# Q/K loop of a transformer layer: the second half's remainder on POOL instead of DVE

**Trace summary.** How to read it: one execution, slowest core, us unless ns; L and a number is a source line. 1 busy time by engine, 2 the same in 40 slices (tenths; PEclk the granted TensorE clock), 3 DMA queues, 4 the chain that set the end, 5 groups by cost and what they waited for, 6 DMA issues and landing times. The chain is left out here.

```text
span 1337.6 us, 24443 instructions
## 1 busy us (share of the span) xinstructions
PE 1217.0 (91%) x7334; PEld 718.3 (54%) x7334; DVE 1020.2 (76%) x1290; ACT 759.2 (57%) x1392; POOL 524.9 (39%) x528
## 2 busy tenths in 40 slices
PE   6787499999999999999999999988899999999997
PEld 5655233333333333333333333326698899899887
DVE  6499878888888888888888888814667557656852
ACT  6445127877777777777778787872413322411320
POOL 3522276666676666400000000003443554355443
PEclk9899659999999999999999999998999999999999
DMA  9245722223122312210112011007723533453322
GB/s 267 54 166 212 227 67 60 78 77 91 57 75 79 89 56 76 68 56 25 44 45 56 25 44 45 1 1 225 225 25 108 117 74 83 119 99 55 108 33 32
DMA packets 113802, 115.04 MB, mean 86 GB/s; under 512 B 39890, under 2 KB 87773, under 8 KB 113761
## 3 DMA queue, kind: packets, MB, share of 16 engines
q1 hardware_dynamic: 90672, 92.86, 23.0%
q0 software_dynamic: 23088, 21.66, 8.7%
HBM read 67.00 MB, written 68.44 MB: 101 GB/s over the span
## 5 line engine op out<-in xcount | busy, mean ns | idle before, releaser
L1139 DVE TENSOR_REDUCE mx<-psum 128x1 f32<-128x1024 f32 x512 | 606.4, 1221 | 74.7 <-PE psum L989 74.1
L1119 ACT ACTIVATE pt<-psum 128x512 f32<-128x512 f32 x1024 | 535.9, 602 | 134.4 <-PE psum L976 131.2
L989 PE MATMUL psum<-kst,qst 48*128 48x512 f32 x1024 | 405.6, 477 | 16.1 <-DVE mx L1139 14.3
L976 PE MATMUL psum<-qst,kst 50*128 50x512 f32 x1024 | 383.9, 453 | 34.3 <-ACT pt L1119 19.8
L976 PEld LDWEIGHTS psum<-qst,kst 50*128 50x128 f32 x1024 | 170.0, 186 | 324.1 <-ACT pt L1119 296.9
L947 POOL DMA_INDIRECT slot_rows<-stage,where x256 | 251.0, 981 | 102.5 <-issue 69.1
L1004 PE MATMUL psum<-pt,vgr 128*17 128x512 f32 x2048 | 273.8, 607 | 0.7 <-ACT pt L1119 0.7
L989 PEld LDWEIGHTS psum<-kst,qst 48*128 48x128 f32 x1024 | 171.9, 191 | 49.3 <-DVE mx L1139 36.1
L1321 POOL COPY turn<-heads 128x256 f32 (+1 forms) x32 | 18.2, 576 | 368.1 <-PEq L1402 349.3
L1445 PE MATMUL psum<-w_high,h_high 128*128 128x256 f32 x512 | 145.0, 283 | 0.0
L1445 PE MATMUL psum<-w_high,h_low 128*128 128x256 f32 x512 | 144.2, 282 | 0.0
(11 more groups left out here) (139 smaller groups left out, 1243.5 us busy)
## 6 DMA issues: line engine op xcount, KB each, us to landing
w<-in_W SPq DMA_DIRECT2D x16, 1024.0 KB, 6.5
qst<-q_parts SPq DMA_DIRECT2D x192, 64.0 KB
kst<-k_parts SPq DMA_DIRECT2D x192, 64.0 KB
rows<-slot_rows SPq DMA_DIRECT2D x8, 1060.0 KB, 5.7
q_parts<-parts SPq DMA_DIRECT2D x16, 512.0 KB, 3.0
k_parts<-parts SPq DMA_DIRECT2D x16, 512.0 KB, 2.8
vgr<-values SPq DMA_DIRECT2D x16, 272.0 KB, 3.0
stage<-xrow POOLq DMA_DIRECT2D x32, 132.5 KB, 2.6
```

The lines of the kernel that those rows point to most:

```text
L976: pe.matmul(ps[:, TB + BANK[("tile", u * HG + n)], :], kst[rows, par, j % HP, kt // 4, kt % 4 * P:(kt % 4 + 1) * P], qst[rows, par, half, ...
L989: last = pe.matmul(ps[:, SB + 2 * (slot_of(s) % 2) + half, :], qst[rows, par, qt // 4, j % HP, qt % 4 * P:(qt % 4 + 1) * P], kst[rows, par ...
L1119: act.activation(pt[:, u % 2, j, :], ps[:, TB + BANK[("tile", u * HG + n)], :], ACT.Exp, scale=SCALE).then_inc(exp_done, 1)
L1139: dve.tensor_reduce(mx[:, qt // 4, j, qt % 4:qt % 4 + 1], ps[:, SB + 2 * (slot_of(s) % 2):SB + 2 * (slot_of(s) % 2) + 2, :] .rearrange("p ...
```

**Timings so far.**

| what | value |
|---|---|
| time, median of 3 runs | 1337.84 us (1337.75 to 1339.88) |
| the profiled execution's own time | 1339.19 us |
| its span | 1337.6 us |
| PE busy | 1217.0 us (91%) |
| DVE busy | 1020.2 us (76%) |
| ACT busy | 759.2 us (57%) |
| POOL busy | 524.9 us (39%) |
| DVE busy from 74 to 134 us, the Q/K loop | 60.0 of 60.0 us |

**Reference program.**

```python
xn = _layernorm(x, axis=-1)
q, k, v = split(xn @ Wq + bq), split(xn @ Wk + bk), split(xn @ Wv + bv)
q, k = _rope(q), _rope(k)
inter = softmax(q @ k.T / sqrt(d)) @ v          # per head
attn = inter @ Wo + bo

scores = softmax(xt @ Wr)
G, idx = top_k(scores.T, N * 2 / E)
h = gelu(einsum('ekd,edh->ekh', xt[idx], W1) + b1)
out = scatter_add(idx, G * (einsum('ekh,ehd->ekd', h, W2) + b2))
x = x + attn + out
```

**Patch.** The remainder of the odd half (w = 1) is computed by POOL, between two search steps; that of the even half stays on VectorE. A new semaphore counts the odd remainders; the stores of the odd half wait for it, and so does VectorE before it writes the odd half of `qr` again. The odd remainders of the last two pairs come after the last search step.

```diff
@@ stores, SyncE
-                        sp.wait_ge(s_q2, b * 8 + (r * 2 + w + 1))
+                        sp.wait_ge(s_q2 if w == 0 else s_q2_odd, b * 4 + (r + 1))
@@ search steps, POOL
-            with pool.Fori(0, COUNTS - 1) as n:
-                next_candidate(n, False)
+            def remainder_odd(t, k):
+                pool.wait_ge(s_q1, t * 2 + 2)
+                pool.tensor_tensor(parts[:, k, 1, 1, :], qr[:, k, 1, :], parts[:, k, 1, 0, :].bitcast(F32),
+                                   ALU.subtract).then_inc(s_q2_odd, 1)
+
+            next_candidate(0, False)
+            next_candidate(1, False)
+            with pool.Fori(0, PAIRS // 2 - 1) as i:
+                for k in range(2):
+                    next_candidate(i * 4 + (2 * k + 2), False)
+                    pool.wait_ge(s_cand, i * 4 + (2 * k + 4))
+                    remainder_odd(i * 2 + k, k)
+                    pool.wait_ge(s_q2_odd, i * 2 + (k + 1))
+                    next_candidate(i * 4 + (2 * k + 3), False)
             next_candidate(COUNTS - 1, True)
+            pool.wait_ge(s_cand, COUNTS + 1)
+            for k in range(2):
+                remainder_odd(PAIRS - 2 + k, k)
+                pool.wait_ge(s_q2_odd, PAIRS - 1 + k)
@@ pairs, VectorE
                     dve.wait_ge(s_prod, t * 4 + 4)
+                    if not (first and r < 2):
+                        dve.wait_ge(s_q2_odd, t - 1)
                     dve.tensor_tensor(qr[:, kb, 1, :], odd_cos, even_sin, ALU.subtract).then_inc(s_rope, 1)
-                    if before:
-                        remainder(t - 1, (r + 3) % 4, 1)
@@ after the loop, VectorE
-            for w in range(2):
-                remainder(PAIRS - 1, 3, w)
+            remainder(PAIRS - 1, 3, 0)
```

More of the change, by code:

```diff
@@ L305, in norm_stage @@
     s_q2 = sem("s_q2")
+    s_q2_odd = sem("s_q2_odd")
     s_ones = sem("s_ones")
```

**After the run.** New time over old: 1.0112, so slower.

| what | before | after |
|---|---|---|
| time, median | 1337.8 us (1335.87 to 1339.88, 4 runs) | 1355.43 us (1351.82 to 1356.94, 4 runs) |
| ratio of the times | | 1.0112, 95% interval 1.0074 to 1.0151 |
| the profiled execution's own time, its span | 1339.19 us, 1337.6 us | 1356.94 us, 1355.3 us |
| mean distance of the even casts, pair 3 to pair 16 | 5.12 us | 6.46 us |
| even cast of the third pair | 78.03 us | 78.99 us |

The kernel became slower by 17.6 us (1355.43 - 1337.8). The whole loss is made before the attention stage: its first matmul comes 20.0 us later (175.83 - 155.82). Of that, 1.0 us is there by the third pair, 17.5 us arise in the 13 pair distances after it, and 1.5 us behind the last pair's cast. In the two profiled executions the rest of the kernel took 2.3 us less (1181.8 - 1179.5), which lies within the spread of single times.

A forecast was written before the change was run, and what follows sets the result against it. The prediction took a loop of cast, search step, POOL's remainder, store and landing to bound the pair at 6.2 us. Terms of 16, 2 and 2 us made 1338 + 20 = 1358; it forecast 1357 us, range 1346 to 1367.

The forecast's parts named there:

- VectorE is back to back, and by VectorE alone the pair would fall to about 4.4 us: Q/K loop: VectorE's period is 5.04 us; the change takes 0.6 us per pair off it, leaving about 4.4 us.
- There are 0.2 us of slack at the cast, and the change uses them up: Q/K loop: the odd store lands at 123.2, the cast needing its buffer comes at about 123.4; the change consumes that slack.
- The loop takes 6.5 us per pair, or 5.9 where the move meets no VectorE work; taken as 6.2: Cast to candidate 2.0 us, POOL's remainder 1.3, hand-offs 0.3, landing 2.9; at 6.2, 1.15 us more per pair, 16 over 14.
- With the attention's loads in flight landings take up to 4.2 us, about 2 us more for the last pairs: Last pairs of the Q/K loop: store landings of up to 4.2 us are now felt, adding about 2 us.
- The last two odd remainders come after the search, about 2 us: End of the Q/K loop: these remainders come ahead of the last stores and loads, adding about 2 us.
- TensorE and the search have room; a lower clock could add some more, and so the range leans up: Q/K loop: TensorE, ScalarE and the search (4 us per pair) have room; a lower TensorE clock could add unsized time.
- The strongest way to the other side: Q/K loop: early POOL remainder, landing not binding, VectorE sets 4.4 us; 9 us gained, kernel 1329 us; faster given 0.10.

**Why the prediction was right.**

The kernel took 1355.43 us, against 1357 forecast and a range of 1346 to 1367; before it took 1337.8 us. A pair is one round of the Q/K loop: Q or K for 512 tokens, in an even and an odd half. The main cause is the one forecast. The change puts the odd half's remainder, and with it the odd half's store, behind a step of the threshold search (ScalarE counts and takes a side, POOL moves the candidate by two small additions), and that step itself waits for ScalarE's even cast of the next pair. The even cast after that one needs the same buffer again and waits until the store has landed in DRAM. So the landing closes a loop of 6.46 us per pair, where VectorE's work had set 5.04 us (5.12 on average, as the last two pairs already waited for landings). Three numbers show it. With four buffers for the parts (the rounded half and its remainder) instead of two and all else as changed, the pair took 4.65 us. With the odd store issued late and no remainder on POOL at all, it took 6.67 us. With POOL's remainder on half its columns, 0.55 us shorter, it took 5.80 us.

Step by step:

- *VectorE is back to back, and by VectorE alone the pair would fall to about 4.4 us.* Right within 0.3 us: with the landing out of the way, by four buffers, it fell to 4.65 us. From one pair to the next VectorE's seven instructions ran with one gap. Its next product started 0.81 us after the start of the odd half of `qr`, where instructions of this kind had followed each other by 0.60 us.
- *There are 0.2 us of slack at the cast, and the change uses them up.* Right: all 14 even casts from the third pair on waited for a landing, up to 1.8 us, 17.5 us in all, against 1.6 us before.
- *The loop takes 6.5 us per pair, or 5.9 where the move meets no VectorE work; taken as 6.2.* Both kinds of pair are there. The pair that began at 118.04 took 6.61 us, with both of the candidate's small additions held behind VectorE (0.58 and 0.52 us instead of 0.19 each; only the first was foreseen). The one that began at 131.20 took 5.89 us, with both at 0.19:

```profile
131.20 0.62 ACT L703 CAST parts<-xt 128x512 fp32r<-128x512 f32 x1 [1.24 <-DMA q_parts<-parts]
...
132.16 0.19 POOL L440 TENSOR_TENSOR move<-side,bits_i 128x1 int32<-128x1 int32 x1 [2.83 <-ACT side L712]
...
132.43 0.19 POOL L442 TENSOR_TENSOR cand<-cand,move 128x1 int32<-128x1 int32 x1
...
132.79 1.28 POOL L446 TENSOR_TENSOR parts<-xt,parts 128x512 fp32r<-128x512 f32 x1 [0.17 <-POOL cand L442]
...
137.09 0.62 ACT L703 CAST parts<-xt 128x512 fp32r<-128x512 f32 x1 [0.58 <-DMA k_parts<-parts]
```

  The mean was mis-sized: most pairs were near the longer kind, 6.46 us instead of 6.2. Over 13 distances that is 17.5 us (6.46 - 5.12, times 13), and with 1.0 us ahead of them 18.5 us, where the sum had 16 for 14 pairs.
- *With the attention's loads in flight landings take up to 4.2 us, about 2 us more for the last pairs.* This term did not come. The last two distances were 6.65 and 6.24 us, no longer than the others, with 3.2 and 3.4 us from the end of POOL's remainder to the cast; so the 4.3 us landing that the profile lists is not one that a cast paid for. The kernel before had already paid for such landings: its last two distances were 5.19 and 5.89 us. That the errors of this step and the one above cancel, 18.5 us against 18, is luck.
- *The last two odd remainders come after the search, about 2 us.* It was 1.5 us, from the last even cast to the attention's first matmul (12.8 us against 11.3).
- *TensorE and the search have room; a lower clock could add some more, and so the range leans up.* No addition is seen: four of the 13 pairs began at a granted clock of 0.50 and took 6.4 us on average, the other nine 6.5. Nor does the range lean up: it goes 11 us below the forecast and 10 above. The sum of the terms was 1358 us, the forecast 1357.
- *The strongest way to the other side: VectorE sets a pair of 4.4 us, and the kernel takes 1329 us.* It needs the landing not to bind. The kernel with four buffers is that case: 1335.27 us, ratio 0.9973 (0.9935 to 1.0012). Its attention stage starts 5.7 us earlier than before, not 9, a gain that the total time does not show clearly.

In all, the attention stage starts 20.0 us later, as the sum had it (16 + 2 + 2). The kernel's time grew by 17.6 us; that the forecast came within 2 us of it owes something to luck too, as single times spread by more.

The prediction counted only one direction of the clash between the two engines, POOL's small work held behind VectorE; in the changed kernel this, with the second addition held too, is the difference between 5.89 and 6.61 us per pair. It left out the other one, VectorE held behind POOL. That did not set the pair here, since every even cast from the third pair on waited for a landing. But it can: with the remainder one search step earlier only three of the 14 casts waited for a landing, POOL's remainder held VectorE's next instruction to 1.55 us instead of 0.68, and the pair took 5.62 us. And with the stores and VectorE's work as before and an idle copy of the remainder on POOL, the pair took 5.82 us. The Trainium skill's page "SBUF — State Buffer", section "Who interferes with whom", says that a VectorE instruction with two SBUF inputs contends with a GpSimd instruction that reads SBUF, and that the one issued first makes the other wait entirely. By that rule both orders should be seen and VectorE's products with one input in PSUM should be free; the traces agree (1.65 us instead of 0.68 for VectorE, 2.46 instead of 1.28 for POOL, 0.74 for the products beside a POOL remainder of 1.28). Which of the two was issued first cannot be read off where they start close together: POOL was the one held where its record starts 0.05 us ahead of VectorE's, and VectorE was where POOL's starts 0.17 us ahead.

**What to carry to other kernels.**

- Before work is moved off the engine that is full, follow its result to the buffer's next writer. If the path through store and landing is nearly as long as the period, and the moved work now starts at a point that hangs on that same writer, its later end costs nearly its full length every period, however idle the new engine is. Here 0.2 us of slack stood against a remainder that starts 2.3 us behind the even cast instead of 1.0 and takes 1.28 us instead of 0.72.
- The cure that worked was more buffers (4.65 us per pair). The work at an earlier point of POOL's sequence, which does not wait for the next cast, took most waits for landings away but left 5.62 us. When a loop is opened, look for the next one. An elementwise instruction on POOL next to one on VectorE with both inputs in SBUF can lock into a phase in which they meet in nearly every period, as in the run with these 5.62 us.
- Where the profile names an engine as what a wait ended on, check it against the count in the code. In the run with the odd store issued late five of POOL's waits, 9.7 us, carry the name of a VectorE instruction that they did not need; the side's end, 0.3 us before each start, is what released them.

**What the runs showed of the hardware.**

- A lower TensorE clock cost this loop nothing on average. In the changed kernel TensorE ran at a granted clock of 0.50, its lower level of 1.2 GHz, for three stretches from the third pair on, one of them from 127.8 to 133.8 us, after a stretch in which it had been busy for 7.16 of 12.8 us (length, then busy us and instructions of PE, PEld, DVE, ACT and POOL, granted clock, DMA share, GB/s):

```profile
115.00:127.80 12.80, 7.16 (x32) 4.79 (x30) 9.24 (x14) 5.10 (x15) 5.96 (x11) 0.98 0.43 164
127.80:133.80 6.00, 6.00 (x18) 4.80 (x17) 3.65 (x6) 2.86 (x9) 2.48 (x6) 0.50 0.46 175
```

  In this stretch the projection came late, and VectorE waited 1.84 us for it. The candidate's additions then met no two-input VectorE instruction and took 0.19 us each, and that pair took 5.89 us instead of 6.6. TensorE was not on the loop, but it moved the engine that was in the way. The other three pairs that began at the lower level took 6.96, 6.65 and 6.24 us, so this is what happened in one pair and no rule.
- The single times of one kernel spread by up to 14 us (1335.18 to 1349.27 us over 31 runs of the kernel before), and they fall into two groups by the mean granted clock of the run: 17 runs at 0.968 to 0.970 took 1335.18 to 1340.68 us, 14 runs at 0.956 to 0.962 took 1343.34 to 1349.27 us. At 860 to 980 us, behind the changed code, the profiles' granted clocks differ too (0.99 and 0.92 in the changed kernel, 0.84 and 0.79 with the late store). So for a change confined to one stage the time to the start of the next stage leaves out a part of the time that varies for other reasons. How much that start itself varies from run to run was not measured; each kernel has one profile.
- Additions on 128 x 1 values on POOL wait as long as large ones behind VectorE. The move, 0.19 us alone, took 1.82 us in the run with the odd store issued late, where three two-input VectorE instructions of 0.68 us followed each other:

```profile
104.77 0.68 DVE L589 TENSOR_TENSOR xt<-xn 128x512 f32<-128x512 f32 x1
104.88 1.82 POOL L443 TENSOR_TENSOR move<-side,bits_i 128x1 int32<-128x1 int32 x1 [2.35 <-ACT side L710]
105.37 0.68 DVE L565 TENSOR_TENSOR parts<-xt,parts 128x512 fp32r<-128x512 f32 x1
105.97 0.68 DVE L593 TENSOR_TENSOR xt<-xn 128x512 f32<-128x512 f32 x1
```
